# Quantised attention: int8 rounding, head by head over 512 queries

## The chip, the cores and the metric

One core of a Trainium2 chip runs the whole kernel. The metric is the device time of one launch in microseconds (us). Five engines work beside each other, each through its own queue in program order: TensorE (PE; its weight loads are the rows PEld), VectorE (DVE), ScalarE (ACT), GpSimd (POOL) and SyncE (SP), which only issues DMAs here. They hand over through semaphores.

## The reference

Two decoder layers over four sequences of 512 tokens by 128 channels: attention, cross attention and a mixture of experts in the first (stages A, B, C of the kernel), then quantised attention (D), a second cross attention (E) and a second mixture of experts (F). The change lies in D:

```python
def quantize(x, width=8, frac=4):
    q = clip(round(x * 16), -128, 127) / 16
xq = quantize(layernorm(x))                              # 512 x 128
q, k, v = xq @ quantize(Wq).T, xq @ quantize(Wkv).T ...  # 16 heads of 8 channels
attn = einsum('bhnd,bhmd->bhnm', quantize(q), quantize(k))
attn = softmax(quantize(attn * 8 ** -0.5), axis=-1)
attn = quantize(attn)
z = einsum('bhnm,bhmd->bhnd', attn, quantize(v))
x = x + quantize(z) @ quantize(Wproj).T + bproj
```

## The kernel before

The program loops twice (`ROUNDS`) over two sequences each (`SLOTS`), and runs stages A to F in every round. Stage D has 128 units per round: a unit is one sequence, one head and 128 queries against all 512 keys. Before, the order of units is by query tile and then head: `s, qt, h = i // 64, i // 16 % 4, i % 16`. All engines walk the same steps `i`, each with its own lag behind it, written out by hand as `j = i - lag`:

- GpSimd and VectorE write `Qmd`, the queries of one tile with all channels but one head's set to zero (L1614 on GpSimd for even units, L1387 on VectorE for odd ones, 128x128 each).
- TensorE multiplies it with the keys into a bank of scores, 128x512 (L867), at step i.
- Rounding: ScalarE (L1100) in two units of three, VectorE (L1438) in the third (`ROUND_V = 3`), adds 1536 and stores fp16, which rounds to whole numbers; VectorE clips the result one step later (L1443).
- ScalarE takes the exponential and its row sum (L1107), two steps behind.
- VectorE takes the reciprocal of the sum (L1431, at i - 3), and GpSimd multiplies, adds 8 and stores bf16, which rounds the probabilities to sixteenths (L1598). I call this instruction **p4**, after the semaphore it raises, `d_p4`; in code it is `grid_probs`, lag 7.
- TensorE transposes the four 128x128 blocks (L875, at i - 6), VectorE copies them out of PSUM (L1425), and TensorE multiplies by the masked values `Vmd` (L890, four matmuls of 128 columns, at i - 8), accumulating 16 heads of a query tile in one bank. The first head also takes off the added 8 (L887).
- Per query tile (8 times a round) z is rounded (L1451, L1454, L1459), multiplied by the output matrix (L898), and added to X with bias and statistics (L1464 to L1474).

The buffers `y16`, `Ed`, `Pb` and `PTd` have three places each, the scores three banks. Work of other stages is put between the steps by `_place("D", step, ...)`: the slot-1 projections of D (steps 26 to 39), cross attention E of slot 0 (93 to 102), the gates of F for slot 0 (113 to 128). GpSimd has in its own loop the normalisation of D slot 1, E slot 0 and F slot 0 (steps 10, 86, 106), each four small instructions and four of 128x128. At the end of D, GpSimd normalises E slot 1 and only then serves F (L1626); TensorE enters F (L915) when the last X has been added.

## Time and profile before

| | us |
|---|---|
| median of three runs | 1527.27 |
| lowest, highest | 1525.49, 1527.27 |
| profiled execution, its own time | 1515.73 |
| its span in the profile | 1514.0 |
| stage D, round 1: first scores to the first matmul of F | 349.3 to 531.2 |
| stage D, round 2: first and last scores | 1098.1 to 1269.5 |

Busy shares of the span: TensorE 84%, VectorE 69%, ScalarE 54%, GpSimd 41%. They are means over six stages; the change is inside one of them, about 182 us of each round. An instruction's duration in the trace is longer than the time until the next one of its engine may start, so both are given below: the duration, and the distance from start to start.

### The profile page before, as it was taken

What the parts mean: (1) busy time and instruction counts of PE and PEld (TensorE: products, weight loads), DVE (VectorE), ACT (ScalarE), POOL (GpSimd) and SP (SyncE); (2) the same over time, 40 slices, a digit from 0 to 9 for tenths busy, and PEclk for the clock granted to TensorE, in tenths of its full rate; (3) what the DMA queues carried; (4) which work ended last, traced back from release to release, by engine and by line L of the source; (5) the groups of instructions that cost most, each with busy time, mean ns of one, the idle gap of its engine ahead of it and who ended that gap; (6) DMA issues with size and microseconds to landing.
All of it is one profiled execution on the core that took longest, in us unless ns stands there. A gap on an engine that the chain in (4) does not pass through costs nothing. (4 is left out here: it accounts for less than half of the span.)

```text
span 1514.0 us, 24604 instructions
## 1 busy us (share of the span) xinstructions
PE 1275.2 (84%) x7562; PEld 798.7 (53%) x7562; DVE 1045.0 (69%) x2935; ACT 820.1 (54%) x1606; POOL 619.8 (41%) x1071
## 2 busy tenths in 40 slices
PE   3899999997776678999848999999977665789997
PEld 1344466544444456777624445665444454567775
DVE  3676544557997857888746765445589887588886
ACT  1455344427886745566415553443288875555663
POOL 3224202115787643445421232110177875344453
PEclk9999999998999798999959999999989997899999
DMA  6000000000000010111010000000000000101111
GB/s 249 1 2 1 1 1 1 1 1 1 2 2 2 15 42 22 48 44 44 15 30 2 1 1 1 0 1 1 1 1 2 1 2 21 36 28 43 42 45 28
DMA packets 16782, 29.55 MB, mean 20 GB/s; under 512 B 1465, under 2 KB 7047, under 8 KB 16263
## 3 DMA queue, kind: packets, MB, share of 16 engines
q1 hardware_dynamic: 16647, 27.92, 5.9%
q8 instruction: 64, 1.05, 0.3%
q14 instruction: 71, 0.58, 0.1%
HBM read 26.86 MB, written 1.05 MB: 18 GB/s over the span
## 5 line engine op out<-in xcount | busy, mean ns | idle before, releaser
L1626 POOL TENSOR_SCALAR hidden_r<-shared_bd 128x512 fp32r<-128x512 f32 x256 | 187.9, 735 | 225.2 <-ACT shared_bd L1121 201.4
L1485 DVE TENSOR_TENSOR hidden_r<-shared_bd,hidden_r 128x512 fp32r<-128x512 f32 x256 | 187.2, 745 | 59.2 <-POOL hidden_r L1626 59.2
L1598 POOL TENSOR_SCALAR shared_bd<-shared_bd,drin 128x512 bf16<-128x512 f32 x256 | 195.6, 764 | 69.6 <-DVE drin L1431 51.3
L875 PE MATMUL low_banks<-cb,shared_bd 128*128 128x128 bf16 x1024 | 109.6, 235 | 93.7 <-POOL shared_bd L1598 54.1
L1107 ACT ACTIVATE shared_bd<-shared_bd 128x512 f32<-128x512 f16 x256 | 159.7, 626 | 52.8 <-DVE shared_bd L1443 27.7
L1121 ACT ACTIVATE shared_bd<-low_banks,small 128x512 f32<-128x512 f32 x172 | 118.3, 689 | 117.0 <-DVE hidden_r L1485 85.8
L875 PEld LDWEIGHTS low_banks<-cb,shared_bd 128*128 128x128 bf16 x1024 | 66.3, 103 | 170.9 <-POOL shared_bd L1598 134.0
L1346 DVE CUSTOM_DVE_ANT_0 low_banks<-low_banks,cb 128x128 f32<-128x128 f32 (+3 forms) x256 | 118.4, 517 | 22.5 <-PE low_banks L716 21.9
L927 PE MATMUL low_banks<-hidden_r,weights_r 128*128 128x512 f32 x256 | 110.0, 430 | 18.2 <-DVE hidden_r L1485 16.9
L1425 DVE COPY shared_bd<-low_banks 128x512 bf16<-128x512 bf16 x256 | 105.4, 412 | 20.1 <-PE low_banks L875 18.6
L1100 ACT ACTIVATE shared_bd<-low_banks 128x512 f16<-128x512 f32 x172 | 102.3, 596 | 18.6 <-PE low_banks L867 5.2
L890 PE MATMUL bank<-shared_bd,masked_v 128*128 128x128 bf16 x1024 | 107.7, 233 | 0.1
L928 PE MATMUL low_banks<-hidden_r,weights_r 128*128 128x512 f32 x256 | 102.5, 400 | 0.0
L929 PE MATMUL low_banks<-hidden_r,weights_r 128*128 128x512 f32 x256 | 102.1, 399 | 0.0
L1121 ACT ACTIVATE shared_bd<-bank,small 128x512 f32<-128x512 f32 x84 | 57.9, 690 | 72.1 <-DVE hidden_r L1485 52.6
L1586 POOL TENSOR_TENSOR shared_bd<-shared_bd,cf 128x256 f32<-128x256 f32 x32 | 23.3, 729 | 176.0 <-ACT shared_bd L1066 175.9
L1059 ACT ACTIVATE shared_bd<-low_banks 128x1024 f32<-128x1024 f32 x32 | 32.8, 1026 | 95.8 <-PE low_banks L793 95.8
L1443 DVE TENSOR_SCALAR shared_bd<-shared_bd 128x512 f16<-128x512 f16 x256 | 82.8, 324 | 0.0
L915 PE MATMUL low_banks<-hidden_r,weights_r 128*128 128x512 f32 x172 | 77.2, 449 | 6.4 <-DVE xTl L1254 5.5
L1048 ACT ACTIVATE shared_acf<-bank 128x512 f32<-128x512 f32 x132 | 64.6, 524 | 32.7 <-PE bank L704 32.3
L1575 POOL TENSOR_SCALAR_AFFINE_SELECT shared_acf<-shared_acf 128x256 f32<-128x256 f32 x88 | 34.8, 408 | 105.7 <-ACT shared_acf L1048 105.2
L927 PEld LDWEIGHTS low_banks<-hidden_r,weights_r 128*128 128x128 f32 x256 | 49.2, 192 | 53.9 <-DVE hidden_r L1485 23.0
(263 smaller groups left out, 3203.2 us busy)
## 6 DMA issues: line engine op xcount, KB each, us to landing
w1F<-in_f_w SPq DMA_DIRECT2D x32, 256.0 KB, 2.7
w2F<-in_f_w SPq DMA_DIRECT2D x32, 256.0 KB, 2.8
cf<-in_const_f SPq DMA_DIRECT2D x1, 1034.5 KB, 4.9
cb<-in_const_b SPq DMA_DIRECT2D x1, 1024.0 KB, 7.0
wBk<-in_b_wk SPq DMA_DIRECT2D x1, 1024.0 KB, 9.8
out<-shared_acf SPq DMA_DIRECT2D x4, 256.0 KB, 2.4
X<-in_x SPq DMA_DIRECT2D x4, 256.0 KB, 2.9
small<-in_w_small SPq DMA_DIRECT2D x1, 709.0 KB
```

Source lines behind the costliest of these rows:

```text
L875: last = tr(bf_bank(2 + j % 2)[:, k * P:k * P + P], Pb[:, j % 3, k * P:k * P + P], ident_b)
L890: last = mm(bank[4 + g % 2][:, 0:P], Vmd[:, k, h * P:h * P + P], PTd[:, j % 3, k * P:k * P + P], start=False, stop=(h == H - 1 and k == T ...
L927: mm(bank[2 + g % 2][:], wh, hh[:, j % 3, :], start=(f == 0), stop=False)
L928: mm(bank[2 + g % 2][:], wh, hl[:, j % 3, :], start=False, stop=False)
L1100: av(y16[:, i % 3, :], score[i % 3][:], ACT.Copy, bias=MAGIC, scale=DSCALE).then_inc(rs["d_y16"], 1)
L1107: av(Ed[:, j % 3, :], y16[:, j % 3, :], ACT.Exp, bias=-MAGIC / GRID, scale=1.0 / GRID, accum_out=dsum[:, j % 4:j % 4 + 1]).then_inc(rs["d_ ...
L1121: av(hid1[:, i % 2, :], score[i % 3][:], ACT.Gelu, bias=b1F[:, e * FT1 + f:e * FT1 + f + 1]) \
L1346: ins = v.tensor_tensor_reduce(both[:, h, :], both[:, h, :], causal_b[:, S - (r + 1) * P:S], -1.0, -NEG, ALU.add, ALU.min, dst[:, h:h + 1])
L1425: v.tensor_copy(PTd[:, j % 3, :], bf_bank(2 + j % 2)[:, 0:S]).then_inc(rs["d_ptc"], 1)
L1485: v.tensor_tensor(hl[:, j % 3, :], hid1[:, j % 2, :], hh[:, j % 3, :], ALU.subtract) \
L1598: g.tensor_scalar(Pb[:, j % 3, :], Ed[:, j % 3, :], drin[:, j % 4:j % 4 + 1], 8.0, ALU.mult, ALU.add).then_inc(rs["d_p4"], 1)
L1626: g.tensor_scalar(hh[:, i % 3, :], hid1[:, i % 2, :], 1.0, 1.0, ALU.mult, ALU.mult).then_inc(rs["f_hi"], 1)
```

## The change

It rounds by converting to int8 (`y8`, `xh`, `ph`, `z8`, `wD8`), where the clip comes with the conversion, so the three-step add, clip, subtract becomes a scaled int8 write and, where bf16 is needed, a plain copy. VectorE now rounds two units of three and ScalarE one (`ACT_ROUNDS = 3`). The order of units becomes head by head, four query tiles each; `Qmd` is made per head for 512 queries, by GpSimd alone; the product with the values waits for the four copies of a head and runs four matmuls of 512 columns; a sequence's z is one bank, rounded and projected once (piece "P"). `Vmd` is filled in quarters. Buffers have four places, `TURN_LAG` is 7 and the p4 lag in GpSimd's loop 4.

```diff
 SLOTS = 2
-ROUND_V = 3
+ACT_ROUNDS = 3
+TURN_LAG = 7
+VM_AT = {0: (0, 1, 2, 3), 45: (4,), 47: (5,), 58: (6,), 74: (7,)}
+Z_AT = (74, 138)
 ROUNDS = B // SLOTS
...
+_place("D", 77, "D", 0, "P")
+_place("D", 140, "D", 1, "P")
...
 at = carver(shared_bd)
-xh = ph = at([P, S], F16)
+PTd = at([P, 2, T, S], BF16)
+y8 = at([P, 4, S], I8)
+xh = ph = at([P, S], I8)
+z8 = at([P, S], I8)
+zq = at([P, S], BF16)
 xq = at([P, S], BF16)
 xqT = at([P, S], BF16)
 QTd = at([P, SLOTS, S], BF16)
 KTd = at([P, SLOTS, S], BF16)
 Vq = at([P, SLOTS, T, D], BF16)
-y16 = at([P, 3, S], F16)
-Ed = at([P, 3, S], F32)
-Pb = at([P, 3, S], BF16)
-PTd = at([P, 3, S], BF16)
+Qmd = at([P, 2, S], BF16)
+at = carver(shared_acf)
+Ed = at([P, 4, S], F32)
+Pb = at([P, 4, S], BF16)
...
-by_v = (j + 1) // ROUND_V
-return (rs["d_y16v"], by_v) if (j + 1) % ROUND_V == 0 else (rs["d_y16"], j + 1 - by_v)
+by_act = j // ACT_ROUNDS + 1
+return (rs["d_yv"], j + 1 - by_act) if j % ACT_ROUNDS else (rs["d_ya"], by_act)
...
         last = mm(b7[:, t * P:t * P + P], OaT[:, t * P:t * P + P], wAo[:], start=True, stop=True)
+elif name == "P":
+    for t in range(T):
+        last = mm(b7[:, t * P:t * P + P], zq[:, t * P:t * P + P], wD[:, 3 * D:4 * D], start=True,
+                  stop=True)
...
 for i in range(STEPS["D"]):
     if i < 2 * UNITS:
-        s = i // UNITS
-        pe.wait_ge(rs["d_qmv"] if i % 2 else rs["d_qm"], i // 2 + 1)
+        s, n, qt = i // UNITS, i // T, i % T
+        if qt == 0:
+            pe.wait_ge(rs["d_qm"], n + 1)
         if i % UNITS == 0:
             pe.wait_ge(rs["dq_ready"], 3 * s + 2)
         if i >= 3:
             pe.wait_ge(*rounded(i - 3))
-        mm(score[i % 3][:], Qmd[:, i % 4, :], KTd[:, s, :], start=True,
+        mm(score[i % 3][:], Qmd[:, n % 2, qt * P:qt * P + P], KTd[:, s, :], start=True,
            stop=True).then_inc(rs["d_s"], 1)
-    j = i - 6
+    j = i - TURN_LAG
     if 0 <= j < 2 * UNITS:
         pe.wait_ge(rs["d_p4"], j + 1)
         if j >= 2:
             pe.wait_ge(rs["d_ptc"], j - 1)
         for k in range(T):
-            last = tr(bf_bank(2 + j % 2)[:, k * P:k * P + P], Pb[:, j % 3, k * P:k * P + P], ident_b)
+            last = tr(bf_bank(2 + j % 2)[:, k * P:k * P + P], Pb[:, j % 4, k * P:k * P + P], ident_b)
         last.then_inc(rs["d_pT"], 1)
-    j = i - 8
-    if 0 <= j < 2 * UNITS:
-        s, h, g = j // UNITS, j % H, j // H
-        if j % UNITS == 0:
-            pe.wait_ge(rs["d_vm"], s + 1)
+    j = i - TURN_LAG - 2
+    if 0 <= j < 2 * UNITS and j % T == T - 1:
+        s, n = j // UNITS, j // T
+        h = n % H
+        if h % 4 == 0:
+            pe.wait_ge(rs["d_vm"], n // 4 + 1)
         if h == 0:
-            if g >= 2:
-                pe.wait_ge(rs["d_xadd"], g - 1)
             for k in range(T):
-                mm(bank[4 + g % 2][:, 0:P], Vq[:, s, k, :], neg8[:], start=(k == 0), stop=False)
+                mm(bank[4 + s][:].rearrange("p (t q) -> p t q", t=T), Vq[:, s, k, :],
+                   neg8[:].unsqueeze(1).broadcast_to([P, T, P]), start=(k == 0), stop=False)
         pe.wait_ge(rs["d_ptc"], j + 1)
         for k in range(T):
-            last = mm(bank[4 + g % 2][:, 0:P], Vmd[:, k, h * P:h * P + P],
-                      PTd[:, j % 3, k * P:k * P + P], start=False,
+            last = mm(bank[4 + s][:], Vmd[:, k, h * P:h * P + P], PTd[:, n % 2, k, :], start=False,
                       stop=(h == H - 1 and k == T - 1))
         last.then_inc(rs["d_pv"], 1)
-    j = i - 15
-    if 0 <= j < 2 * UNITS and j % H == H - 1:
-        g = j // H
-        pe.wait_ge(rs["d_zq"], g + 1)
-        mm(bank[4 + g % 2][:, P:2 * P], zq[:, g % 2, :], wD[:, 3 * D:4 * D], start=True,
-           stop=True).then_inc(rs["d_out"], 1)
     pieces("D", i)
-pe.wait_ge(rs["d_xadd"], SLOTS * T)
+pe.wait_ge(rs["piece_free"], NTH["D", SLOTS - 1, "P"] + 1)
...
-av(ph[:], b7[:], ACT.Copy, bias=MAGIC, scale=1.0 / GRID).then_inc(free, 1)
+av(ph[:], b7[:], ACT.Copy, scale=1.0 / GRID).then_inc(free, 1)
...
 for i in range(STEPS["D"]):
-    if i < 2 * UNITS and (i + 1) % ROUND_V:
+    if i < 2 * UNITS and i % ACT_ROUNDS == 0:
         act.wait_ge(rs["d_s"], i + 1)
-        if i >= 3:
-            act.wait_ge(rs["d_exp"], i - 2)
-        av(y16[:, i % 3, :], score[i % 3][:], ACT.Copy, bias=MAGIC,
-           scale=DSCALE).then_inc(rs["d_y16"], 1)
-    j = i - 2
+        if i >= 4:
+            act.wait_ge(rs["d_exp"], i - 3)
+        av(y8[:, i % 4, :], score[i % 3][:], ACT.Copy, scale=DSCALE).then_inc(rs["d_ya"], 1)
+    j = i - 1
     if 0 <= j < 2 * UNITS:
-        act.wait_ge(rs["d_clip"], j + 1)
-        if j >= 3:
-            act.wait_ge(rs["d_p4"], j - 2)
-        av(Ed[:, j % 3, :], y16[:, j % 3, :], ACT.Exp, bias=-MAGIC / GRID, scale=1.0 / GRID,
+        act.wait_ge(*rounded(j))
+        if j >= 4:
+            act.wait_ge(rs["d_p4"], j - 3)
+        av(Ed[:, j % 4, :], y8[:, j % 4, :], ACT.Exp, scale=1.0 / GRID,
            accum_out=dsum[:, j % 4:j % 4 + 1]).then_inc(rs["d_exp"], 1)
     if i in SPLIT_0:
         split_weight(0, SPLIT_0.index(i))
     pieces("D", i)
 av(gelu_first[:], neghalf[:, 0:1], ACT.Gelu)
-act.wait_ge(rs["d_xadd"], SLOTS * T)
+act.wait_ge(rs["piece_free"], NTH["D", SLOTS - 1, "P"] + 1)
...
         dve.wait_ge(full, NTH["D", 0, "T"] + 1)
-    chain(v.tensor_scalar(xh[:], xn[:, s].rearrange("p t d -> p (t d)"), GRID, MAGIC,
-                          ALU.mult, ALU.add))
-    chain(v.tensor_scalar(xh[:], xh[:], QLO, QHI, ALU.max, ALU.min))
-    v.tensor_scalar(xq[:], xh[:], -MAGIC, None, ALU.add).then_inc(rs["xq_ready"], 1)
+    chain(v.tensor_scalar(xh[:], xn[:, s].rearrange("p t d -> p (t d)"), GRID, None, ALU.mult))
+    v.tensor_copy(xq[:], xh[:]).then_inc(rs["xq_ready"], 1)
     dve.wait_ge(rs["xq_ready"], s + 1)
 elif stage == "D" and name in "QKV":
     dve.wait_ge(free, n + 1)
-    chain(v.tensor_scalar(ph[:], ph[:], QLO, QHI, ALU.max, ALU.min))
     dst = {"Q": QTd[:, s, :], "K": KTd[:, s, :],
            "V": Vq[:, s].rearrange("p t d -> p (t d)")}[name]
-    v.tensor_scalar(dst, ph[:], -MAGIC, None, ALU.add).then_inc(rs["dq_ready"], 1)
+    v.tensor_copy(dst, ph[:]).then_inc(rs["dq_ready"], 1)
     dve.wait_ge(rs["dq_ready"], 3 * s + "QKV".index(name) + 1)
+elif name == "P":
+    dve.wait_ge(full, n + 1)
+    xs = X[:, s].rearrange("p t d -> p (t d)")
+    v.scalar_tensor_tensor(xs, b7[:], GRID ** -2, xs, ALU.mult, ALU.add).then_inc(free, 1)
+    dve.wait_ge(free, n + 1)
...
 for i in range(STEPS["D"]):
-    if i in (0, UNITS + 7):
-        s = i // UNITS
-        dve.wait_ge(rs["dq_ready"], 3 * s + 3)
-        if s:
-            dve.wait_ge(rs["d_pv"], UNITS)
-        v.tensor_copy(vdiag(Vmd), Vq[:, s].rearrange("p t (h c) -> p t h c", c=DK)) \
-            .then_inc(rs["d_vm"], 1)
-    j = i - 6
+    if i in VM_AT:
+        for q in VM_AT[i]:
+            s, o = q // NG, q % NG * 4
+            dve.wait_ge(rs["dq_ready"], 3 * s + 3)
+            if s:
+                dve.wait_ge(rs["d_pv"], o + 4)
+            v.tensor_copy(vdiag(Vmd)[:, :, o:o + 4, :],
+                          Vq[:, s].rearrange("p t (h c) -> p t h c", c=DK)[:, :, o:o + 4, :]) \
+                .then_inc(rs["d_vm"], 1)
+    j = i - TURN_LAG - 1
     if 0 <= j < 2 * UNITS:
+        n, qt = j // T, j % T
         dve.wait_ge(rs["d_pT"], j + 1)
-        if j >= 3:
-            dve.wait_ge(rs["d_pv"], j - 2)
-        v.tensor_copy(PTd[:, j % 3, :], bf_bank(2 + j % 2)[:, 0:S]).then_inc(rs["d_ptc"], 1)
-    j = i - 3
+        if n >= 2:
+            dve.wait_ge(rs["d_pv"], n - 1)
+        v.tensor_copy(PTd[:, n % 2, :, qt * P:qt * P + P],
+                      bf_bank(2 + j % 2)[:, 0:S].rearrange("p (t q) -> p t q", t=T)) \
+            .then_inc(rs["d_ptc"], 1)
+    j = i - 4
     if 0 <= j < 2 * UNITS:
         dve.wait_ge(rs["d_exp"], j + 1)
         if j >= 4:
             dve.wait_ge(rs["d_p4"], j - 3)
         v.reciprocal(drin[:, j % 4:j % 4 + 1], dsum[:, j % 4:j % 4 + 1]).then_inc(rs["d_rin"], 1)
-    if i % 2 == 0 and 0 < i < 2 * UNITS - 3:
-        mask_queries(i + 3)
-    if i < 2 * UNITS and (i + 1) % ROUND_V == 0:
+    if i < 2 * UNITS and i % ACT_ROUNDS:
         dve.wait_ge(rs["d_s"], i + 1)
-        if i >= 3:
-            dve.wait_ge(rs["d_exp"], i - 2)
-        v.tensor_scalar(y16[:, i % 3, :], score[i % 3][:], DSCALE, MAGIC, ALU.mult,
-                        ALU.add).then_inc(rs["d_y16v"], 1)
-    j = i - 1
-    if 0 <= j < 2 * UNITS:
-        dve.wait_ge(*rounded(j))
-        v.tensor_scalar(y16[:, j % 3, :], y16[:, j % 3, :], QLO, QHI, ALU.max, ALU.min) \
-            .then_inc(rs["d_clip"], 1)
+        if i >= 4:
+            dve.wait_ge(rs["d_exp"], i - 3)
+        v.tensor_scalar(y8[:, i % 4, :], score[i % 3][:], DSCALE, None, ALU.mult) \
+            .then_inc(rs["d_yv"], 1)
     if i in SPLIT_0:
         split_weight(0, SPLIT_0.index(i))
-    late, g = (i + 1) % H, (i + 1) // H - 1
-    if late == 10 % H and 0 <= g < 2 * T:
...
+    if i in Z_AT:
+        s = Z_AT.index(i)
+        dve.wait_ge(rs["d_pv"], H * (s + 1))
+        v.tensor_copy(z8[:], bank[4 + s][:]).then_inc(rs["d_z8"], 1)
+    if i - 1 in Z_AT:
+        s = Z_AT.index(i - 1)
+        dve.wait_ge(rs["d_z8"], s + 1)
+        v.tensor_copy(zq[:], z8[:]).then_inc(rs["d_zq"], 1)
...
 if j < 0:
     return
 pool.wait_ge(rs["d_rin"], j + 1)
-if j >= 3:
-    pool.wait_ge(rs["d_pT"], j - 2)
-g.tensor_scalar(Pb[:, j % 3, :], Ed[:, j % 3, :], drin[:, j % 4:j % 4 + 1], 8.0,
+if j >= 4:
+    pool.wait_ge(rs["d_pT"], j - 3)
+g.tensor_scalar(Pb[:, j % 4, :], Ed[:, j % 4, :], drin[:, j % 4:j % 4 + 1], 8.0,
                 ALU.mult, ALU.add).then_inc(rs["d_p4"], 1)
...
         norm("F", 0, i - UNITS - 42)
-    if i % 2 == 0:
-        s, qt, h = i // UNITS, i // H % T, i % H
-        if i % UNITS == 0:
-            pool.wait_ge(rs["dq_ready"], 3 * s + 1)
-        if i >= 4:
-            pool.wait_ge(rs["d_s"], i - 3)
-        g.tensor_scalar(Qmd[:, i % 4, :], QTd[:, s, qt * P:qt * P + P], headmask[:, h:h + 1], 1.0,
-                        ALU.mult, ALU.mult).then_inc(rs["d_qm"], 1)
-    grid_probs(i - 7)
-for j in range(2 * UNITS - 7, 2 * UNITS):
+    if i % T == 0:
+        for n in ((0, 1) if i == 0 else (i // T + 1,)):
+            if n >= 2 * H:
+                continue
+            s, h = n // H, n % H
+            if h == 0:
+                pool.wait_ge(rs["dq_ready"], 3 * s + 1)
+            if n >= 2:
+                pool.wait_ge(rs["d_s"], T * (n - 1))
+            g.tensor_scalar(Qmd[:, n % 2, :], QTd[:, s, :], headmask[:, h:h + 1], 1.0, ALU.mult,
+                            ALU.mult).then_inc(rs["d_qm"], 1)
```

How the order on the engines moves, at the three places that the prediction speaks of.

GpSimd in the steady part of stage D (`Qmd<-` or, in the changed kernel, `shared_bd<-shared_bd,cf` masks queries; `,drin` is p4; `xn<-` the last of a normalisation). Before:

```order
L1543 TENSOR_SCALAR xn<-X,rstd,nmr 128x128
L1614 TENSOR_SCALAR Qmd<-shared_bd,cf 128x128
L1598 TENSOR_SCALAR shared_bd<-shared_bd,drin 128x512 x2
L1614 TENSOR_SCALAR Qmd<-shared_bd,cf 128x128
L1598 TENSOR_SCALAR shared_bd<-shared_bd,drin 128x512 x2
```

Of the change:

```order
L1511 TENSOR_SCALAR xn<-X,rstd,nmr 128x128
L1566 TENSOR_SCALAR shared_acf<-shared_acf,drin 128x512 x2
L1585 TENSOR_SCALAR shared_bd<-shared_bd,cf 128x512
L1566 TENSOR_SCALAR shared_acf<-shared_acf,drin 128x512 x4
L1585 TENSOR_SCALAR shared_bd<-shared_bd,cf 128x512
L1566 TENSOR_SCALAR shared_acf<-shared_acf,drin 128x512 x4
```

Four units took two masks of 128x128 beside four p4; now one mask of 128x512.

VectorE, three steps of the steady part (COPY takes the transposed blocks out of PSUM, `<-low_banks` or `<-bank` TENSOR_SCALAR rounds, `shared_bd<-shared_bd` clips). Before:

```order
L1425 COPY shared_bd<-low_banks 128x512
L1431 RECIPROCAL drin<-dsum 128x1
L1387 TENSOR_SCALAR Qmd<-shared_bd,cf 128x128
L1443 TENSOR_SCALAR shared_bd<-shared_bd 128x512
L1425 COPY shared_bd<-low_banks 128x512
L1431 RECIPROCAL drin<-dsum 128x1
L1438 TENSOR_SCALAR shared_bd<-bank 128x512
L1443 TENSOR_SCALAR shared_bd<-shared_bd 128x512
L1425 COPY shared_bd<-low_banks 128x512
L1431 RECIPROCAL drin<-dsum 128x1
L1387 TENSOR_SCALAR Qmd<-shared_bd,cf 128x128
L1443 TENSOR_SCALAR shared_bd<-shared_bd 128x512
```

Of the change:

```order
L1420 COPY shared_bd<-low_banks 128x4x128
L1428 RECIPROCAL drin<-dsum 128x1
L1433 TENSOR_SCALAR shared_bd<-low_banks 128x512
L1420 COPY shared_bd<-low_banks 128x4x128
L1428 RECIPROCAL drin<-dsum 128x1
L1433 TENSOR_SCALAR shared_bd<-bank 128x512
L1420 COPY shared_bd<-low_banks 128x4x128
L1428 RECIPROCAL drin<-dsum 128x1
```

The clips and masks are gone, and one more unit of three is rounded here.

VectorE at the end of stage D, from the last copies on. Before:

```order
L1425 COPY shared_bd<-low_banks 128x512 x3
L1451 TENSOR_SCALAR zh<-bank 128x128
L1454 TENSOR_SCALAR zh<-zh 128x128
L1459 TENSOR_SCALAR zq<-zh 128x128
L1464 SCALAR_TENSOR_TENSOR X<-bank,X 128x128
L1468 TENSOR_TENSOR X<-X,small 128x128
L1471 BN_STATS st<-X 128x6
L1474 BN_AGGR mv<-st 128x2
```

Of the change:

```order
L1420 COPY shared_bd<-low_banks 128x4x128 x4
L1440 CAST shared_bd<-bank 128x512
L1444 CAST shared_bd<-shared_bd 128x512
L1222 SCALAR_TENSOR_TENSOR X<-bank,X 128x512
L1224 TENSOR_TENSOR X<-X,small 128x512
L1158 BN_STATS st<-X 128x6 x4
L1161 BN_AGGR mv<-st 128x2 x4
```

The same work for the last sequence, 512 wide once instead of 128 wide for its last tile.

## Rows read from the trace of the kernel before

**Rows 1.** The profile's page, busy us, share of the span and count
```profile
PE 1275.2 (84%) x7562; PEld 798.7 (53%) x7562; DVE 1045.0 (69%) x2935; ACT 820.1 (54%) x1606; POOL 619.8 (41%) x1071
```

**Rows 2.** Busy us (x instructions) by stretch, TensorE clock, DMA share, GB/s
```profile
353.00:453.40 100.40, 71.91 (x747) 44.85 (x747) 88.61 (x349) 87.02 (x222) 81.75 (x133) 0.95 0.01 2
453.40:528.50 75.10, 51.14 (x485) 36.20 (x483) 61.43 (x231) 53.84 (x140) 51.31 (x80) 0.84 0.03 9
```

**Rows 3.** The same view, the GpSimd line that makes p4 alone
```profile
353.00:453.40 100.40, 59.86 (x80) 0.95 0.01 2
453.40:528.50 75.10, 37.99 (x48) 0.84 0.03 9
```

**Rows 4.** Waits from 349 to 532: us in total, times, longest
```profile
PEld low_banks L875 <- POOL shared_bd L1598: 66.7, 99, 3.9
...
POOL shared_bd L1598 <- DVE drin L1431: 25.5, 27, 2.5
```

**Rows 5.** Timeline of GpSimd: start us, us until the last of the row ends
```profile
415.42 1.48 POOL L1598 TENSOR_SCALAR shared_bd<-shared_bd,drin 128x512 bf16<-128x512 f32 x2
...
442.61 0.39 POOL L1614 TENSOR_SCALAR Qmd<-shared_bd,cf 128x128 bf16<-128x128 bf16 x1
443.08 1.58 POOL L1598 TENSOR_SCALAR shared_bd<-shared_bd,drin 128x512 bf16<-128x512 f32 x2
444.76 0.43 POOL L1614 TENSOR_SCALAR Qmd<-shared_bd,cf 128x128 bf16<-128x128 bf16 x1
```

**Rows 6.** The instructions of L1598: duration ns min/median/max, first and last start us
```profile
L1598 POOL TENSOR_SCALAR shared_bd<-shared_bd,drin x128: 692/695/2929, 353.1 to 527.7; 128x512 bf16<-128x512 f32 x128
```

**Rows 7.** Groups by line, stage D of round 1: busy us, mean ns, idle before
```profile
L1598 POOL TENSOR_SCALAR shared_bd<-shared_bd,drin 128x512 bf16<-128x512 f32 x128 | 97.8, 764 | 34.6 <-DVE drin L1431 25.5
...
L1425 DVE COPY shared_bd<-low_banks 128x512 bf16<-128x512 bf16 x128 | 52.7, 412 | 10.3 <-PE low_banks L875 9.3
L1100 ACT ACTIVATE shared_bd<-low_banks 128x512 f16<-128x512 f32 x86 | 51.2, 596 | 9.3 <-PE low_banks L867 2.6
L1443 DVE TENSOR_SCALAR shared_bd<-shared_bd 128x512 f16<-128x512 f16 x128 | 41.0, 320 | 0.0
...
L1438 DVE TENSOR_SCALAR shared_bd<-bank 128x512 f16<-128x512 f32 x42 | 28.6, 682 | 0.1
```

**Rows 8.** Timeline of all engines within two units, 411 to 414
```profile
412.17 0.40 DVE L1425 COPY shared_bd<-low_banks 128x512 bf16<-128x512 bf16 x1
412.20 0.39 PE L890 MATMUL bank<-shared_bd,masked_v 128*128 128x128 bf16 x4
...
412.50 0.15 DVE L1431 RECIPROCAL drin<-dsum 128x1 f32<-128x1 f32 x1
412.57 0.23 DVE L1387 TENSOR_SCALAR Qmd<-shared_bd,cf 128x128 bf16<-128x128 bf16 x1
412.72 0.68 DVE L1438 TENSOR_SCALAR shared_bd<-bank 128x512 f16<-128x512 f32 x1
...
413.32 0.28 DVE L1443 TENSOR_SCALAR shared_bd<-shared_bd 128x512 f16<-128x512 f16 x1
```

**Rows 9.** Timeline at the end of the stage
```profile
525.95 0.63 PE L875 MATMUL low_banks<-cb,shared_bd 128*128 128x128 bf16 x4
...
526.37 0.63 PE L890 MATMUL bank<-shared_bd,masked_v 128*128 128x128 bf16 x4
...
529.82 0.29 DVE L1451 TENSOR_SCALAR zh<-bank 128x128 f16<-128x128 f32 x1 [0.49 <-PE bank L890]
...
530.90 0.29 DVE L1464 SCALAR_TENSOR_TENSOR X<-bank,X 128x128 f32<-128x128 f32 x1 [0.33 <-PE bank L898]
...
531.24 0.50 PE L915 MATMUL low_banks<-hidden_r,weights_r 128*128 128x512 f32 x1 [0.39 <-DVE X L1464]
...
532.15 0.20 POOL L1527 TENSOR_SCALAR ve<-mv 128x4 f32<-128x4 f32 x1 [3.77 <-DVE mv L1474]
...
536.15 1.21 POOL L1626 TENSOR_SCALAR hidden_r<-shared_bd 128x512 fp32r<-128x512 f32 x2
```

72 lines of the change are left out of this document (17 added, 55 removed).

## The prediction

> **What bounds the kernel now.** I read the page first [rows 1]: TensorE is busy 84% of the span and GpSimd 41%, but these are means over six stages, and the change touches only stage D. So the second view is the stretch [rows 2]. From the first p4 of round 1 to the 80th it is 100.4 us, in which VectorE is busy 88.6 and ScalarE 87.0, GpSimd 81.8 and TensorE 71.9. From the 81st on it is 75.1 us, and nobody is above 82%. The counts in [rows 3] say how much was done: 80 units in 100.4 us (1.255 us each), then 48 in 75.1 (1.565 each). The third view is the waits [rows 4]: what TensorE's weight loads wait for longest is p4 on GpSimd (66.7 us in 99 waits), and GpSimd in turn waits 25.5 us for VectorE's reciprocal. So the chain runs GpSimd, TensorE, VectorE, and back.
>
> How full is GpSimd where nothing else disturbs? Its timeline [rows 5] has mask, p4, p4, mask without a gap: from 442.61 to 444.76 are 2.15 us for two units, **1.08 us a unit**. Two p4 in a row take 1.48 us when undisturbed; less 0.695 for the second (the median duration [rows 6]), a p4 takes a **slot of 0.785 us**. Here the two take 1.58, and over the stage a p4 lasts 764 ns in the mean [rows 7]. VectorE's slots come from [rows 8], start to start: copy 0.33, reciprocal 0.07, mask 0.15, rounding 0.60; the clip lasts 0.28 there, and its slot is 0.08 shorter than its duration, as the mask's is: 0.20 (its mean duration is 320 ns [rows 7]). Per unit that is 0.33 + 0.07 + 0.15/2 + 0.60/3 + 0.20 = 0.875, plus z and X, plus whatever the clips and masks are held up. Both engines are close to the 1.08.
>
> **The change part by part.** All sums are for one round and start from the profiled execution.
>
> *GpSimd.* Two masks of 128x128 per four units become one of 128x512. None of that size is in the trace before. From below it costs no less than the 128x128 one, 0.39 us [rows 5]; from above I give it a p4 with the worst mean duration, 0.764 + 0.09 = 0.85. I take p4's own slot, 0.785, since it is the same kind of instruction over the same 512 elements. Four units are then 5 x 0.785 = 3.93 us, **0.98 a unit**, if p4 keeps the undisturbed slot.
>
> Does it? The surplus of p4 (764 against 695 ns) and of the clip (320 ns in the mean for a slot of 0.20) appear on the two engines that both work SBUF to SBUF here. The change takes away exactly the clips and VectorE's masks. What VectorE keeps reads PSUM, except 128x1 reciprocals. If the surplus has another cause, p4 costs 0.07 more: 160 instructions x 0.07 = 11 us a round given back. I take none, because undisturbed pairs of 1.48 us stand in the trace beside such PSUM reads. The Trainium skill ("SBUF — State Buffer", section "Who interferes with whom") says that VectorE in a two-port mode and GpSimd lock each other out for a whole instruction, and that a read from PSUM does not use the shared pair; by that rule the surplus goes. The Trainium skill speaks against this move too ("GPSIMD Engine Reference", section 3.1): about 1.8 cycles an element, 768 ns for 512. By that the period would be 5 x 0.86 / 4 = 1.07 us and half the gain would be lost; the row has 695 ns for such an instruction, and the row decides.
>
> *VectorE.* It loses the clip (0.20) and the mask (0.075), rounds two units of three instead of one (+0.20), and keeps copy and reciprocal: 0.33 + 0.07 + 0.40 = **0.80 a unit**. Two unknowns: the int8 write of the rounding and the copy into a place with rows 128 wide. Bounds for each: no faster than now, and for the copy no slower than the 128x512 read of f32 from PSUM, slot 0.60 instead of 0.33. I take the old slots, since only the destination differs.
>
> *ScalarE.* It is busy 87.0 us over the first 80 units [rows 2], 1.09 a unit by durations that overlap. A rounding lasts 0.596 [rows 7], and one unit in three less of them takes 0.20 off: 0.89 at most. It leaves the bound, if its conversions to and from int8 cost what those of fp16 do.
>
> *TensorE.* The columns are the same: 16 matmuls of 128 become 4 of 512. A burst of four takes 0.39 us [rows 8] with its tail; three such per unit, with overlap about 0.7. The product for a head comes in one piece, some 0.9 us in every fourth step. Score banks run three units ahead and `Ed` and `Pb` four, so a pause of 0.9 is covered by the three p4 (2.4 us) that GpSimd still has before it. If that cover were gone, it would cost up to 32 x 0.9 = 29 us.
>
> So GpSimd with 0.98 becomes the bound and VectorE has 0.18 a unit to spare.
>
> *First 80 units.* 80 x 0.98 = 78.5. The normalisation of D slot 1 sits in this stretch: from 532.15 to 536.15 GpSimd does one [rows 9], 4.0 us. The projections of slot 1, the one wide z and X for slot 0 (piece "P") and the start with few units in flight are mostly in VectorE's spare time; I leave 3.5 us. Sum 86.0 against 100.4: **-14.4**.
>
> *Last 48.* Against 1.08 a unit the stretch has 75.1 - 51.8 = 23.3 us of extra, the work for E and F placed between the steps. Of it about 3.6 is z and X of three query tiles, which go. VectorE's path is then 48 x 0.80 + 19.7 = 58.1; GpSimd's is 48 x 0.98 + 2 normalisations x 4.0 = 55.0. They are nearly level and in places in series, so the stretch is longer than either: 62 (bounds 58, and 66 where both normalisations add to VectorE's path). **-13.1**.
>
> *End of the stage.* The four instructions from z to X are now 512 wide in series behind the last product, and that product is 4 x 0.2 long. z takes 0.68 [rows 7] instead of 0.29 (a 128x512 read of PSUM; 0.29 at 529.82 [rows 9]), its copy about 0.4 instead of 0.35, X 0.70 instead of 0.29, the product and its projection 0.5 more: +1.4. After it the bias and the statistics are 1.9 us instead of 0.9, and this is not hidden, since GpSimd waits for the statistics (at 532.15 after 3.77 idle) and serves F only after the normalisation, at 536.15 [rows 9]: +1.1. **+2.5**.
>
> The stage's start stays: TensorE, table load and the first exponential are the same. The shorter preparation of weights, in front of the loop, is under 1 us and I count it at nothing; the loads cover it. Stages A, B, C and F have the same instructions.
>
> Sum: -14.4 - 13.1 + 2.5 = -25 a round, **-50 us** for two. The profiled execution took 1515.73, so it would be about 1466. The median of the runs, 1527.27, stands 11.5 above it; I put the same difference on it: **1477 us**.
>
> **The rivals.**
>
> *A: GpSimd becomes the bound, as above.* For it: its queue without gaps [rows 5] and the waits [rows 4]. Range from the bounds: the last stretch at 58 and the first without the 3.5 give -33 a round, 1461; the surplus of p4 staying (11) gives -14, 1499.
>
> *B: VectorE stays the bound.* The strided copy takes 0.60: 0.80 + 0.27 = 1.07 a unit. First stretch 80 x 1.07 + 3 = 89 (-11), last 48 x 1.07 + 19.7 = 71 (-4): with the end -12.5 a round, **1502**. Against it: the 128 columns of a row still lie together. Nearly the same time comes if the pieces of E and F are bound by their latencies and the last stretch gives nothing: -14.4 + 2.5, 1503.
>
> *C: slower, by TensorE's clock.* The granted clock is 0.95 in the first stretch and 0.84 in the last [rows 2]. At the half clock (1.2 GHz) four transposes start 0.42 us ahead of the product behind them (525.95 and 526.37, each lasting 0.63 instead of 0.39 [rows 8, 9]), so a unit takes three times that, 1.26 us. TensorE now works in bursts with waits for GpSimd between. If the half clock held through the stage, 128 x 1.26 = 161 plus normalisations, E and F (some 24) gives 185 against 175.5, and with the end +12 a round: **1551**. It decides once the half clock holds for more than about 25 / (128 x 0.28) = 70% of the stage. Against it: columns per us rise, not fall, and the stage now has the full clock most of the time.
>
> *D: no change to speak of.* The hand-over by heads exposes the piece of 0.9 us at TensorE each time: 29 us back against 25 gained, **about 1535**, or half of it and nothing remains. For it: the strict order of steps. Against it: the three p4 in hand.
>
> **How the numbers follow.** A has 0.72, B with its like 0.16, C 0.04, D 0.08. The predicted time is A's. The range should leave out C and most of D below its better half, so it reaches from 1450 (A with the projections free as well and the stretch for E and F at its bound, and some 10 us for the spread of the baseline) to 1508 (B plus that spread). A measurement of this kernel tells 0.2% (3 us) from no change. A and B are faster, D is split over same and slower: faster 0.88, same 0.04, slower 0.08.
>
> **What would show it.** In the profile after: p4 at 695 ns mean; GpSimd's mask 128x512 near 0.70 and five instructions of GpSimd in 3.9 us without a gap; VectorE's int8 rounding near 682 ns and its copy at 410; the first 80 p4 in about 86 us and the last 48 in about 62; F starting some 4.3 us after the last p4 instead of 2.8. A copy of 680 ns would be B, a half clock through the stage C, gaps on GpSimd with TensorE busy on the product D. Wrong would also be a GpSimd that waits for reciprocals through the first stretch.

## The result, and the profile after

The changed kernel takes **1509.29 us** (median of 4 runs, 1506.18 to 1514.32) beside 1526.38 (4 runs, 1523.49 to 1527.27) for the one before on the same chip: ratio 0.9894, 95% interval 0.9864 to 0.9925. It is faster by 1.1%, or 17 us, which is a third of the 50 us forecast, and the time lies outside the range of 1450 to 1508. The profiled execution took 1509.27 with a span of 1507.6.

Single executions of this program differ by more than one part of stage D does, because stage A varies by itself: from its first to its last score product it took 111.9 and 111.4 us in the two rounds of before, 114.6 and 114.4 after, 118.5 and 111.9 in a repeat of before. The p4 stretch of stage D repeats within about 1 us: 174.6 and 174.7 before, 165.5 and 164.8 after. So I compare stage D by the times from the first p4 to the 81st and from there to the last.

| p4 of round 1, us | first 80 units | last 48 units |
|---|---|---|
| before | 100.4 | 74.2 |
| after | 90.3 | 75.2 |
| forecast for after | 86.0 | 62 |

The border between the two columns does not cut the same work in both kernels. GpSimd starts the normalisation of E slot 0 at its step 86, which is ahead of the 80th p4 in the kernel before (lag 7) and ahead of the 83rd after (lag 4). In the trace of before its first small instruction stands at 449.67, and the 81st p4 starts at 453.48. So before has 2.5 to 3 us of it in the first column, and after has all of it in the second. The sum of both columns is free of this: 174.6 before, 165.5 after.

(The window of 75.1 us in [rows 2] ends a little behind the last p4's start; the like window below has 75.80.) The page of the kernel after, and the windows as in [rows 2]; of each line the number behind the stretch is its length, then the busy us of each engine:

```profile
PE 1275.5 (85%) x6746; PEld 769.9 (51%) x6746; DVE 999.9 (66%) x2568; ACT 768.9 (51%) x1520; POOL 592.0 (39%) x1007
```

```profile
355.90:446.30 90.40, 67.29 (x501) 35.70 (x500) 74.48 (x238) 70.19 (x196) 73.01 (x109) 0.94 0.01 1
446.30:522.10 75.80, 49.28 (x325) 28.01 (x326) 51.95 (x159) 45.02 (x123) 47.97 (x73) 0.82 0.03 8
```

VectorE has 14 us less to do in the first stretch and 9.5 less in the second; the second is not shorter. Nobody there is busy more than 69%. What fell away became waiting, as the waits of 446.3 to 522.1 show (total, times, longest):

```profile
ACT shared_acf L1107 <- POOL shared_acf L1566: 25.6, 22, 3.6
POOL shared_acf L1566 <- DVE drin L1428: 22.6, 13, 3.5
...
PE low_banks L884 <- DVE shared_bd L1420: 13.7, 11, 2.0
```

Where nothing disturbs, the kernel does what was forecast. GpSimd's timeline (against [rows 5]): one mask and four p4 in 3.90 us without a gap, 0.98 a unit.

```profile
407.46 0.69 POOL L1585 TENSOR_SCALAR shared_bd<-shared_bd,cf 128x512 bf16<-128x512 bf16 x1
408.24 3.04 POOL L1566 TENSOR_SCALAR shared_acf<-shared_acf,drin 128x512 bf16<-128x512 f32 x4
411.36 0.69 POOL L1585 TENSOR_SCALAR shared_bd<-shared_bd,cf 128x512 bf16<-128x512 bf16 x1
```

The groups by line, stage D of round 1 (against [rows 7]; busy us, mean ns): the copy with rows of 128 costs what it did, the int8 writes too.

```profile
L1566 POOL TENSOR_SCALAR shared_acf<-shared_acf,drin 128x512 bf16<-128x512 f32 x128 | 90.9, 710 | 42.2 <-DVE drin L1428 32.9
...
L1420 DVE COPY shared_bd<-low_banks 128x512 bf16<-128x512 bf16 x128 | 52.7, 415 | 12.8 <-PE low_banks L884 12.1
...
L1433 DVE TENSOR_SCALAR shared_bd<-low_banks 128x512 int8<-128x512 f32 x43 | 29.2, 680 | 5.6 <-PE low_banks L876 5.6
```

What happens among the pieces of E. The timeline of TensorE, VectorE and GpSimd at E's scores (step 94), with the last D score before them (458.59) and the next one (461.87):

```profile
458.00 0.75 PE L629 MATMUL bank<-cf,xn 128*128 128x128 f32 x4
458.59 0.38 PE L876 MATMUL low_banks<-shared_bd 128*128 128x512 bf16 x1
...
460.01 0.46 PE L674 MATMUL bank<-kq,xnT 128*128 128x96 f32 x2 [0.81 <-ACT xnT L975]
...
461.87 0.38 PE L876 MATMUL bank<-shared_bd 128*128 128x512 bf16 x1
...
462.07 0.48 DVE L1233 TENSOR_REDUCE emax<-bank 128x4 f32<-128x308 f32 x1 [2.37 <-PE bank L675]
...
463.52 0.15 DVE L1428 RECIPROCAL drin<-dsum 128x1 f32<-128x1 f32 x1
...
463.76 0.69 POOL L1566 TENSOR_SCALAR shared_acf<-shared_acf,drin 128x512 bf16<-128x512 f32 x1 [3.54 <-DVE drin L1428]
```

TensorE waits 0.81 us for ScalarE's copy of `xnT`, makes E's scores in 1.9 us, and D's next score stands behind both: 3.3 us between two D scores that are else 0.98 apart. VectorE waits 2.37 us for those scores with a copy and a reciprocal behind it. GpSimd, 3.54 us idle, is last in the chain. Nobody is short of capacity; all stand in line. At F's rank parts VectorE's instructions of 1.2 us do the same, and a second thing shows: two p4 take 3.42 us instead of 1.47.

```profile
498.63 3.42 POOL L1566 TENSOR_SCALAR shared_acf<-shared_acf,drin 128x512 bf16<-128x512 f32 x2 [1.70 <-DVE drin L1428]
```

```profile
498.46 1.20 DVE L1284 TENSOR_TENSOR cmp<-cmp,cf 128x1024 bf16<-128x1024 bf16 x1
499.58 1.21 DVE L1286 TENSOR_TENSOR cmp<-Lg 128x1024 bf16<-128x1024 f32 x1
```

The end of the stage, against [rows 9]: from the last p4 (521.3) to GpSimd's first work for F at 532.23 are 10.9 us, before 8.4 (527.7 to 536.15).

```profile
524.06 0.69 DVE L1440 CAST shared_bd<-bank 128x512 int8<-128x512 f32 x1 [1.13 <-PE bank L898]
...
528.53 0.20 POOL L1495 TENSOR_SCALAR ve<-mv 128x4 f32<-128x4 f32 x1 [6.52 <-DVE mv L1161]
...
532.23 1.20 POOL L1597 TENSOR_SCALAR hidden_r<-shared_bd 128x512 fp32r<-128x512 f32 x2
```

### The profile page after: what moved, and what is told of

It is laid out like the page before. It is cut to its first block and busy times, and to the rows that moved or that the text cites. A ratio compares the mean times of both kernels' runs of the same rounds, so it can differ in the third digit from the quotient of the medians.

```text
span 1507.6 us, 22247 instructions
## 1 busy us (share of the span) xinstructions
PE 1275.5 (85%) x6746; PEld 769.9 (51%) x6746; DVE 999.9 (66%) x2568; ACT 768.9 (51%) x1520; POOL 592.0 (39%) x1007
## 5 line engine op out<-in xcount | busy, mean ns | idle before, releaser
L1597 POOL TENSOR_SCALAR hidden_r<-shared_bd 128x512 fp32r<-128x512 f32 x256 | 183.7, 718 | 230.2 <-ACT shared_bd L1121 199.7
L1566 POOL TENSOR_SCALAR shared_acf<-shared_acf,drin 128x512 bf16<-128x512 f32 x256 | 181.8, 710 | 83.8 <-DVE drin L1428 65.3
L1107 ACT ACTIVATE shared_acf<-shared_bd 128x512 f32<-128x512 int8 x256 | 159.9, 626 | 92.4 <-POOL shared_acf L1566 86.1
L884 PE MATMUL low_banks<-cb,shared_acf 128*128 128x128 bf16 x1024 | 109.1, 235 | 91.3 <-DVE shared_bd L1420 49.6
L884 PEld LDWEIGHTS low_banks<-cb,shared_acf 128*128 128x128 bf16 x1024 | 75.1, 105 | 163.3 <-POOL shared_acf L1566 86.1
L1350 DVE CUSTOM_DVE_ANT_0 low_banks<-low_banks,cb 128x128 f32<-128x128 f32 (+3 forms) x256 | 118.7, 518 | 25.7 <-PE low_banks L725 25.5
L1420 DVE COPY shared_bd<-low_banks 128x512 bf16<-128x512 bf16 x256 | 105.5, 415 | 25.7 <-PE low_banks L884 24.0
L898 PE MATMUL bank<-shared_bd,masked_v 128*128 128x512 bf16 x256 | 76.9, 429 | 1.0 <-DVE shared_bd L1420 1.0
L876 PE MATMUL low_banks<-shared_bd 128*128 128x512 bf16 x172 | 72.2, 424 | 4.8 <-DVE shared_bd L1433 3.8
L1495 POOL TENSOR_SCALAR ve<-mv 128x4 f32<-128x4 f32 x24 | 5.4, 227 | 172.1 <-DVE mv L1161 171.3
```

The source lines that it names most:

```text
L884: last = tr(bf_bank(2 + j % 2)[:, k * P:k * P + P], Pb[:, j % 4, k * P:k * P + P], ident_b)
L1107: av(Ed[:, j % 4, :], y8[:, j % 4, :], ACT.Exp, scale=1.0 / GRID, accum_out=dsum[:, j % 4:j % 4 + 1]).then_inc(rs["d_exp"], 1)
L1350: ins = v.tensor_tensor_reduce(both[:, h, :], both[:, h, :], causal_b[:, S - (r + 1) * P:S], -1.0, -NEG, ALU.add, ALU.min, dst[:, h:h + 1])
L1420: v.tensor_copy(PTd[:, n % 2, :, qt * P:qt * P + P], bf_bank(2 + j % 2)[:, 0:S].rearrange("p (t q) -> p t q", t=T)) \
L1566: g.tensor_scalar(Pb[:, j % 4, :], Ed[:, j % 4, :], drin[:, j % 4:j % 4 + 1], 8.0, ALU.mult, ALU.add).then_inc(rs["d_p4"], 1)
L1597: g.tensor_scalar(hh[:, i % 3, :], hid1[:, i % 2, :], 1.0, 1.0, ALU.mult, ALU.mult).then_inc(rs["f_hi"], 1)
```

## The experiments

The theories: **H**, pieces hold an engine in its program order, and D's instructions stand behind; **W**, the sum of VectorE's work counts; **N**, GpSimd's normalisations cost in full; **C**, TensorE's clock. In the last runs **L** is H with a size: a block costs its length less the lead, which is what GpSimd has in hand when the block begins. All measured stretches in one table (us, round 1, first p4 to 81st, 81st to last):

| run | first 80 | last 48 | median us |
|---|---|---|---|
| before_again | 100.6 | 74.0 | 1521.4 |
| late_before | 97.9 | 54.6 | 1537.74 |
| late_after | 91.0 | 48.5 | 1537.0 |
| lag_after | 86.5 | 71.6 | 1498.79 |
| norm_after | 90.7 | 52.3 | 1516.83 |
| rec3_after | 89.0 | 72.8 | 1508.61 |
| lag_act2 | 85.9 | 70.6 | 1499.91 |
| int8_before | 94.5 | 67.8 | 1500.98 |
| int8_lag | 93.2 | 69.1 | 1495.3 |
| int8_space | 93.5 | 69.5 | 1499.72 |
| int8_n110 | 93.5 | 67.7 | 1491.32 |
| space_act2 | 85.9 | 64.9 | 1482.7 |
| lag_maskv | 82.1 | 71.0 | 1496.71 |
| blocks_late | 97.7 | 68.2 | 1584.81 |
| space_maskv | 78.3 | 62.4 | 1455.94 |

The kernel before had medians of 1521.47 to 1525.87 (7 runs each) beside them. lag_after, lag_act2, int8_before, int8_space, space_act2 and space_maskv are medians of four runs; the other times are of one run, and only their stretches are used.

**Are the pieces the cause? late_before, late_after, before_again.** All pieces of E and F for slot 0, and their normalisations, stand behind the last unit, in the order of before and of after:

```diff
-for _i, _p in ((93, "T"), (94, "scores"), (96, "exp"), (98, "probs"), (101, "turn"), (102, "out")):
+for _i, _p in ((132, "T"), (133, "scores"), (134, "exp"), (135, "probs"), (136, "turn"), (137, "out")):
```

> The kernel before with the work of E and F for slot 0 moved from between the units to behind the last one (steps 132 to 142), and its two normalisations on GpSimd behind the last p4. Nothing is left out. Both theories: the last 48 units run like undisturbed ones, 1.08 to 1.12 us each, 52 to 54 us instead of 75. The moved work then stands by itself and shows its own length, with nothing beside it.

> The changed kernel with the same move. If the extra of the last stretch is waiting in line (theory H: every piece holds VectorE in program order until other engines have answered, and what GpSimd has in hand is used up), the last 48 units take 0.98 us each, 47 to 49 us, so that undisturbed the change gives 5 us here and the moved work takes as long as in late_before, within 2 us. If the change made units themselves slower late in the stage (theory C: half clock, or the product of a head in one piece), they stay above 1.1 us each, over 53 us.

> The kernel before once more, to see what of the two traces differs by itself. In the changed kernel's trace stage A is 2.7 us longer in each round (114.6 and 114.4 us from its first to its last scores, against 111.9 and 111.4), though its instructions are the same. If that belongs to the execution and not to the change, stage A of this trace may lie anywhere in 111 to 115. If it belongs to the change, it is 111.4 to 111.9 again. Stage D: first to last p4 174.6 us in either case.

Without pieces and normalisations of E and F the last 48 units take 54.6 us in the order of before and 48.5 after. With them they take 74.2 and 75.2. That is 19.6 us more before and **26.7 after**, but 2.5 us of before's share stand in its first 80 units (100.4 against 97.9). Over both stretches the pieces with their normalisations cost 22.1 us before (174.6 less 152.5) and **26.0 after** (165.5 less 139.5), in round 2 22.4 and 25.7. The change gives 13.0 us where nothing is placed between the units and 9.1 where it is. The difference lies behind the normalisation of E: from unit 88 on the pieces cost 18.4 us before and 22.8 after, in units 72 to 87, where that normalisation stands in both, 4.1 and 3.5. Moving the pieces out is no remedy, as they then stand by themselves: both kernels take 1537 us. The window of late_after's last 48 units:

```profile
453.80:503.00 49.20, 36.19 (x279) 19.76 (x276) 39.74 (x125) 37.27 (x104) 39.61 (x58) 0.93 0.04 12
```

Theory C finds no support in before_again: over the two rounds of before and of its repeat the last 48 units had a granted clock of 0.85, 0.88, 0.82 and 0.85 and took 74.2, 74.0, 73.9 and 74.1 us; in int8_before below, 0.85 and 0.92 gave 67.8 and 67.9. All of these are in the order of before.

**Is VectorE held in line? lag_after.** VectorE serves each piece one step later than the others, at equal work:

```diff
-                        pieces("D", i)
+                        pieces("D", i - 1)
```

> The changed kernel; VectorE does its share of every piece inside stage D one step later than the other engines (pieces of step i - 1), so that what it waits for has mostly come. Theory H: VectorE's waits inside pieces (12 to 14 us a round for scores, X, gates and weights) shrink by more than half, the last 48 units take 66 to 70 us instead of 75.8, the units 24 to 40 win 1 to 2 us, and the kernel is 12 to 18 us faster than the changed one, about 1493. Theory W (it is VectorE's work, 52 us busy and the chain through it, not the waits): last 48 units within 2 us of 75.8, and the kernel at 1505 to 1510.

It is faster than the kernel before, ratio 0.984 (0.9759 to 0.9921), and its two stretches sum to 158.1 us, those of after to 165.5. The first 80 come to 86.5, the forecast's 86.0: the projections of slot 1 had held VectorE, which I had put in its spare time. The last 48 gain only 3.6, to 71.6: between H's 66 to 70 and W's 74 to 78. VectorE's waits inside the pieces of E and F did shrink, from 9.1 us to 2.4. Its timeline says why that gave so little: VectorE no longer waits for E's scores, but for D's, since TensorE is still held.

```profile
457.04 0.69 DVE L1433 TENSOR_SCALAR shared_bd<-bank 128x512 int8<-128x512 f32 x1 [2.30 <-PE bank L876]
```

**The price of a normalisation: norm_after.** late_after with E's normalisation back at step 86.

> The changed kernel with the pieces of E and F of slot 0 behind the last unit, but with GpSimd's normalisation of E slot 0 back at its step 86 of stage D. It measures that one term by itself: late_after had 48.4 us for the last 48 units, all at 0.98-1.01 a unit. If GpSimd is the bound there and cannot win anything back (theory N, and theory H says the same): 48.4 + 4.0 = 52.4, and the surplus stands in the group of units 88 to 95 or the next. If GpSimd still has some units in hand that it catches up with (it ran at the pace of another engine): 48.4 to 50.0. If theory W holds (VectorE's work in the pieces), a normalisation in which VectorE has no part costs nothing: 48.4.

The last 48 take 52.3, or 3.8 more, all in units 80 to 87 (1.48 a unit instead of 0.98). Theory N holds for this normalisation with no piece beside it, and with it the forecast's term of 4.0 for one.

**More lead for GpSimd, less work for VectorE: rec3_after, lag_act2.** The reciprocal at `i - 3` instead of `i - 4`; and, on top of lag_after, `ACT_ROUNDS = 2`.

> The changed kernel with one number different: VectorE takes the reciprocal of a unit at step i - 3 instead of i - 4, so that GpSimd may have one more unit in hand when VectorE is held in a piece. Theory H (VectorE is held in line by pieces; GpSimd starves when the block is longer than what it has in hand): each of the some five long blocks of the last 48 units becomes shorter for GpSimd by up to one unit, 0.98 us, so 75.1 - (3 to 5) = 70 to 72 for the last 48; the first 80 stay at 90 or lose up to 1. Theory W (the sum of VectorE's work in the pieces sets the time): 75, since no work goes. Against both: the reciprocal may now stand in VectorE's queue before its sum is ready and hold the rounding behind it, then the steady units rise above 0.98 and the stage is longer.

> The kernel of lag_after (VectorE serves the pieces one step later) with ACT_ROUNDS = 2: VectorE rounds every second unit instead of two of three. VectorE's path falls by 0.60 x (2/3 - 1/2) = 0.10 to 0.70 a unit, ScalarE's rises from some 0.85 to 0.95 by durations. Steady units stay at 0.98 (GpSimd) in every theory, unless ScalarE becomes the bound (then 1.0 to 1.05). Theory H: only the time that VectorE needs to catch up after a block falls, so the last 48 go from 71.6 to 69 to 71. Theory W: the last 48 fall by all of 48 x 0.10 = 4.8 to 66.8, since VectorE's work is the sum that counts. Total for H: 1494 to 1499, for W: 1489.

One unit more of lead gives 2.4 us in the last 48 (H said 3 to 5, W none). 4.8 us less work for VectorE gives 1.0 (W said 4.8, H 0.6 to 2.6). The whole kernel takes 1499.91, as lag_after did within a microsecond or so, ratio 0.9841 (0.9791 to 0.9892) to the kernel before. Both speak for H and against W; in size H was too generous for the first.

**The rounding alone: int8_before.** The order of before with int8 scores:

```diff
-av(y16[:, i % 3, :], score[i % 3][:], ACT.Copy, bias=MAGIC,
-   scale=DSCALE).then_inc(rs["d_y16"], 1)
+av(y16[:, i % 3, :], score[i % 3][:], ACT.Copy, scale=DSCALE).then_inc(rs["d_y16"], 1)
...
-v.tensor_scalar(y16[:, j % 3, :], y16[:, j % 3, :], QLO, QHI, ALU.max, ALU.min)
```

> The order of the kernel before (by query tile, masks of 128x128 by VectorE and GpSimd, products 128 wide, VectorE rounds one unit of three), with one part of the change alone: scores are rounded by the int8 conversion, so the clip of VectorE goes. VectorE's path is then 0.33 + 0.07 + 0.075 + 0.20 = 0.675 a unit, GpSimd's 0.785 + 0.195 = 0.98. Steady units at 0.98 to 1.02 instead of 1.08 to 1.10. Theory H with VectorE at only 0.675: the pieces of E and F still block in line, so the last 48 fall from 74.2 by the steady gain and little more, to 69 to 71. Theory W: VectorE has 0.2 us a unit less work, 48 x 0.2 = 9.6, to 65. First 80: 100.4 - 80 x 0.1 = 92. A round thus gains 11 to 18 us; total 1491 to 1504, which would say that the clip's going is the whole gain, and that the order by heads and VectorE's second rounding bring nothing or cost.

Ratio 0.9872 (0.9822 to 0.9923): **the rounding of the scores alone gives as much as the whole change.** By the trace it gives more: its stretches and the end of the stage take 162.3 + 8.4 = 170.7 us a round, those of after 165.5 + 10.9 = 176.4. The last 48 at 67.8 lie between H's 69 to 71 and W's 65. p4 has 697 ns in its first 80 units (748 before, 696 after), so its surplus hangs on what went here, the clips. The order by heads and VectorE's second rounding add nothing as they stand. Between int8_before and after the first 80 fall from 94.5 to 90.3 and the last 48 rise from 67.8 to 75.2; some 2.5 us of either is the border. In after the reciprocal comes a step later and VectorE has more to do per unit; rec3_after gave 3.7 of 165.5 us back, and what the rest belongs to is not shown.

**Pieces further apart: space_act2, int8_lag, int8_space, int8_n110.**

```diff
-for _i, _p in ((93, "T"), (94, "scores"), (96, "exp"), (98, "probs"), (101, "turn"), (102, "out")):
+for _i, _p in ((93, "T"), (96, "scores"), (97, "exp"), (99, "probs"), (102, "turn"), (103, "out")):
...
-(115, "gate"), (116, "rank0"), (117, "rank1"), (118, "rank2"), (121, "gate2"),
+(115, "gate"), (117, "rank0"), (119, "rank1"), (121, "rank2"), (123, "gate2"),
...
-                        if i in SPLIT_0:
-                            split_weight(0, SPLIT_0.index(i))
+                        if i - 2 in SPLIT_0:
+                            split_weight(0, SPLIT_0.index(i - 2))
```

> The kernel of lag_act2 with the pieces of E and F of slot 0 set further apart, nothing else: E's scores at step 96 instead of 94 (its exp, probs, turn, out at 97, 99, 102, 103), F's three rank parts two steps apart instead of one, and VectorE's subtraction for the first weight split two steps behind ScalarE's. The work is the same; only what stands still in line falls. The trace of the changed kernel shows three kinds of blocks there: TensorE holds D's scores for 3.3 us while it waits for ScalarE's copy of xnT and then makes E's scores; VectorE has 1.2 us instructions of the ranks between reciprocals; VectorE waits 1.2 us twice for ScalarE's split. Theory H (blocks in line, longer than what GpSimd has in hand): the last 48 fall from 70.6 to 62 to 66. Theory W (the work in the pieces): 70 to 71, since no work goes. If H holds only for the waits and not for the rank parts: 66 to 68. Total for H: 1482 to 1492.

The last 48 fall from 70.6 to **64.9** at equal work; total 1482.7, ratio 0.9712 (0.9638 to 0.9786). This is H's number (62 to 66), and W (70 to 71) is out for the order by heads.

In the order by query tile the same steps did nothing:

> The kernel of int8_before (order by query tile, int8 rounding of the scores alone) with VectorE serving the pieces one step later, as lag_after did for the changed kernel. It asks whether order and share of VectorE matter for the blocks. Theory H: as in the changed kernel (-7.4 us a round in all, of which 3.8 in the first 80), so the p4 stretch falls from 162.3 to 155 to 158. If the shorter queue of VectorE (0.675 a unit) already wins back what the blocks cost: 161 to 162.

> int8_lag with the same new steps for the pieces of E and F as space_act2. Theory H: the last 48 at 60 to 64 instead of 67.8, the p4 stretch at 150 to 153, total 1478 to 1486, below the changed kernel by 1.5 to 2%. Theory W: last 48 at 66 to 68, total 1492 to 1496.

> int8_space with GpSimd's normalisation of F slot 0 at its step 110 instead of 106, and F's pieces four steps later. If the 5.7 us wait of GpSimd for the statistics was what int8_space lost: the last 48 units fall from 69.3 to 63 to 66, the p4 stretch from 163 to 157 to 160. If the order by query tile is the reason: 68 to 70.

Here H missed each time. Serving VectorE's pieces later left the two stretches at 162.2 us together (162.3 in int8_before; H said 155 to 158). The new steps left them at 163.0 (H said 150 to 153), ratio 0.9825 (0.9755 to 0.9895). One reason was my own: the moved piece made GpSimd wait in its queue for the statistics before F's normalisation, with p4 behind it (waits of int8_space):

```profile
POOL ve L1521 <- DVE mv L1160: 5.7, 1, 5.7
```

With that normalisation and F's pieces four steps later the last 48 went from 69.5 to 67.7. That is 1.8 us for a wait of 5.7, and nearer to the 68 to 70 that were to show that the order is the reason than to the 63 to 66 for the wait. Why this order does not profit stays open, and H is shown for the order by heads alone.

**GpSimd lighter: lag_maskv.** The masks of a head on VectorE, so GpSimd has p4 alone.

> The kernel of lag_after with the head's query mask (128x512 bf16, one per four units) on VectorE instead of GpSimd. GpSimd's path is then 0.785 a unit, VectorE's 0.80 + about 0.20/4 = 0.85 to 0.90. If GpSimd is the bound of the steady units, as I say: 0.98 falls to 0.85 to 0.92, units 40 to 71 show it. If VectorE or the latency of the loop bounds them: 0.98 stays, or more. For the last 48 theory H says that GpSimd, with 0.1 us a unit to spare, wins part of each block back: from 71.6 to 64 to 68; theory W says that VectorE's added work of 48 x 0.05 to 0.1 comes on top: 74 to 76.

Units 40 to 63 take 0.86 to 0.92 instead of 0.98, so GpSimd bounded the steady units. The last 48 stay at 71.0: neither H's 64 to 68 nor W's 74 to 76. So a GpSimd with time to spare does not win the blocks back by itself. A faster GpSimd also empties what it has in hand sooner. I worked that lead out from the traces as p4's start less its reciprocal's end. In late_after it is mostly 1.2 to 2.2 us in units 50 to 70 and 88 to 119. Among the pieces of after it is 0.1 to 1.3 in units 90 to 101 and 112 to 127; while GpSimd catches up behind a normalisation (units 82 to 89 and 102 to 109) it is up to 5.4. In lag_maskv it is 0.1 to 0.5 in nearly all units but those. In late_before, the order of before without pieces, it is only 0.1 to 1.1.

**What a block costs: blocks_late.** late_after with idle VectorE work of known length at seven steps.

```diff
+BLOCKS = {48: 2, 64: 4, 88: 4, 94: 4, 106: 2, 109: 2, 112: 2}
...
+for _ in range(BLOCKS.get(i, 0)):
+    chain(v.tensor_tensor(cmp1[:], before[:].unsqueeze(1).broadcast_to([P, T, E1, E1]),
+                          before[:].unsqueeze(1).broadcast_to([P, T, E1, E1]), ALU.mult))
```

> late_after (no piece of E or F between the units) with idle work of VectorE put in as blocks: k instructions of 128x1024 in series, about 1.17 us each by the rank instructions of the changed kernel, at the end of step 48 (k = 2), 64 (4), 88 (4), 94 (4), 106, 109 and 112 (2 each). Theory L, loss = length less lead in hand: step 48 about 0.9 us; step 64 about 2.7 (4.7 less 2.0); step 88 about 2.5; step 94, six units later, when only 6 x 0.18 = 1.1 is refilled, about 3.6; step 106 about 0.3, steps 109 and 112 about 1.9 each. Last 48 units: 48.4 + 10.2 = 58.6. Theory W (VectorE's sum): 48 x 0.80 + 14 x 1.17 = 54.8 or less, and the block at 94 costs no more than the one at 88. If every block were paid in full: 48.4 + 16.4 = 64.8.

The blocks lasted 2.91, 6.10, 5.74, 5.12, 3.03, 2.48 and 2.84 us. The first cost 2.3 us and the second 4.5; the other five (19.2 us together) cost 19.7, that is, **all of it**, where L had 10.2. The sum of VectorE (48 x 0.80 + 19.2 = 57.6) is 10.6 below the 68.2 measured, so W is out again; but L, which gave the first two 0.9 and 2.7, was too generous as well: the last 48 were to take 58.6. The timelines of VectorE and GpSimd show what it left out:

```profile
413.27 2.91 DVE L1437 TENSOR_TENSOR cmp<-cf 128x1024 bf16<-128x1024 f32 x2
```

```profile
413.57 1.54 POOL L1585 TENSOR_SCALAR shared_bd<-shared_bd,cf 128x512 bf16<-128x512 bf16 x1
415.20 2.32 POOL L1570 TENSOR_SCALAR shared_acf<-shared_acf,drin 128x512 bf16<-128x512 f32 x2
...
481.42 0.69 POOL L1570 TENSOR_SCALAR shared_acf<-shared_acf,drin 128x512 bf16<-128x512 f32 x1 [5.47 <-DVE drin L1429]
```

Beside the block a mask takes 1.54 us instead of 0.69, and two p4 take 2.32 instead of 1.48. So GpSimd does less in the block than its lead allows, and the price of these blocks holds both, the standing in line and the slower GpSimd; the run does not part them. The last row belongs to the block that follows six units behind another, 5.12 us long: GpSimd idles 5.47 us, with nothing in hand.

**Both remedies: space_maskv.** space_act2 with the masks on VectorE.

> space_act2 with the query masks of a head on VectorE, as in lag_maskv. Per unit then: GpSimd 0.785, VectorE 0.70 + 0.05 to 0.1, ScalarE some 0.86 by slots (exponential with its row sum 0.61, half a rounding 0.25). Theory L: steady units at 0.86 to 0.92 instead of 0.98, so the first 80 at 80 to 83 instead of 86; in the last 48 GpSimd's two normalisations cost less in full, but nothing is in hand for blocks: 61 to 65 instead of 64.9. Total 1466 to 1482. If TensorE or the loop's latency takes over as the bound: as space_act2, 1483.

**1455.94 us** (1454.47 to 1467.32), ratio 0.9572 (0.9529 to 0.9615), below both kernels and below what I expected. Units 40 to 63 take 0.79 to 0.84, instead of 0.86 to 0.92 in lag_maskv, from which it differs there by `ACT_ROUNDS = 2`. Its windows (busy us in the order of [rows 2]):

```profile
353.50:431.80 78.30, 63.78 (x491) 36.63 (x491) 69.91 (x240) 72.48 (x208) 59.29 (x89) 0.93 0.01 2
431.80:495.00 63.20, 45.15 (x339) 26.61 (x337) 51.01 (x166) 47.35 (x131) 44.26 (x64) 0.92 0.03 9
```

## Why the prediction was wrong

*What bounds the steady units after, the slots, the surplus: right.* GpSimd at 0.98 a unit stands in the timeline, and lag_maskv, which frees GpSimd, is faster there. The 1.08 of before was a little low: undisturbed units took 1.10 to 1.22 (late_before). Its mask 128x512 took 0.69 (0.70 forecast), the rounding 680, the copy 415. p4's surplus went with the clips (mean 764 to 710 over the stage, 696 in its first 80 units). The row's 695 ns decided rightly against the estimate of 768 from the Trainium skill ("GPSIMD Engine Reference", section 3.1).

*First 80 units: right in kind, 4 us off.* 90.3 instead of 86.0; and of the 10.1 us gained 2.5 are the border, as E's normalisation begins there only before. The term "mostly in VectorE's spare time; I leave 3.5 us" was too small: the projections held VectorE in line. lag_after, which only takes that wait away, has 86.5.

*Last 48: the step that failed.* "VectorE's path is then 48 x 0.80 + 19.7 = 58.1 ... 62". I took the 19.7 us of E and F as work in VectorE's path, beside which a faster unit is a gain. For the pauses of the pieces the sum had no term but the 4 us from 58 to 62; the cover that the prediction named, "the three p4 (2.4 us) that GpSimd still has before it", was meant for the product of a head. Above 48 x 0.98 = 47 us of units that left 15 us for E and F with both normalisations; late_after shows 26.7. Measured are 75.2 for the stretch, against 74.2 before. The pieces are blocks: waits and work of TensorE, ScalarE and VectorE in line, behind which D's scores, roundings and reciprocals stand. Their price did not sink with VectorE's shorter path (22.1 us before, 26.0 after, over both stretches); it sank when they were moved apart (space_act2: -5.7 at equal work). What GpSimd has in hand against them is 1.2 to 2.2 us where no piece and no normalisation stands. It refills by 0.98 - 0.80 = 0.18 us a unit: in late_after it grew from 0.1 at unit 38 to 1.9 at unit 48. Among the pieces, a few units apart, it is not there. Whether it made this worse that GpSimd had become the bound is not shown: lag_maskv gave GpSimd time to spare, and the last 48 fell by 0.6 only.

The prediction named this outcome in a side sentence of rival B ("the pieces of E and F are bound by their latencies and the last stretch gives nothing", 1503), at a chance shared with B. The trace of before had it to read: its D scores at E's piece start at 464.34 and at 468.16, 3.8 us apart, and p4 at 470.06 comes after 2.44 us idle for VectorE's reciprocal. The prediction used only the sum of the stretch.

```profile
464.34 0.38 PE L867 MATMUL low_banks<-shared_bd,Qmd 128*128 128x512 bf16 x1
...
466.30 0.46 PE L665 MATMUL bank<-kq,xnT 128*128 128x96 f32 x2 [1.08 <-ACT xnT L974]
...
468.16 0.38 PE L867 MATMUL bank<-shared_bd,Qmd 128*128 128x512 bf16 x1
...
470.06 0.69 POOL L1598 TENSOR_SCALAR shared_bd<-shared_bd,drin 128x512 bf16<-128x512 f32 x1 [2.44 <-DVE drin L1431]
```

*End of the stage: right.* +2.5 forecast, 10.9 - 8.4 = +2.5 measured.

*The rivals.* B's strided copy at 680 ns: no, 415. C: no; the clock in the last stretch was 0.82 against 0.84, and the stretch does not follow it (before_again). D, the pause at each head's product: no; late_after runs at 0.98 through units 80 to 111 with 8 such products.

*The sum.* Per round: -10.1 (forecast -14.4), +1.0 (forecast -13.1), +2.5 (+2.5): -6.6, or -13 for two. Stage A, untouched, was 5.7 us longer in the two rounds of the profiled execution after, which leaves -7.5 beside the -6.5 between the two profiled executions. Between the medians are -17: the profiled execution of before lay 10.7 us below its median, the one of after on its median, and no trace shows where that difference sits. The forecast had added the like difference of before, 11.5 us, on top of its sum.

What stays open: why the order by query tile does not gain from spaced pieces, and why the same pieces cost 22.1 us in the one order and 26.0 in the other. The later reciprocal is a part (rec3_after gives 3.7 of the stretch back, 2.4 of it in the last 48), VectorE's larger share may be one; a smaller lead is not, since undisturbed it is larger after (1.2 to 2.2 us) than before (0.1 to 1.1).

## What to carry to other kernels

Work placed between the steps of a software pipeline is to be costed as blocks, not as busy time: read in the timeline how long the bottleneck's feeders go without serving it, compare that with what the bottleneck has in hand at that moment, and ask how fast it refills. When a change makes the units shorter, the blocks stay, so try placing them anew: dependents two or three steps apart, and an engine a step behind the one it waits for. In the order by heads the step behind gave 7.4 us a round (165.5 to 158.1) and the distance 5.7 (156.5 to 150.8); in the order by query tile both gave nothing, so it has to be measured. And run the simple part of a change by itself: here the rounding alone gave all that the whole did. Where two orders of work are compared by stretches, see that the border cuts the same work in both.

## What the hardware showed beyond that

VectorE instructions from SBUF to SBUF stretched GpSimd's beside them: with two VectorE instructions of 128x1024 running, one 128x512 mask of GpSimd took 1.54 us instead of 0.69; in the changed kernel one p4 took 2.64 us between rank instructions. The Trainium skill ("SBUF — State Buffer", section "Who interferes with whom") says that a VectorE instruction with two SBUF inputs contends with a GpSimd instruction that reads SBUF. These have two such inputs, and the trace agrees. Conversion to int8 cost what the one to fp16 did (VectorE 680 ns against 682, ScalarE 580 against 596), and stage A, untouched, took 111.4 to 118.5 us in executions of one and the same kernel.
